# TensorE's pairs of the four expert layers: straight code with constant waits in place of a loop of eight pairs

### What does this kernel compute?

```python
# layers 0 and 2 (F = 256), one expert per token
for e in range(E):
    gate = jnp.where(tok2exp == e, weights, 0.0)
    h = jax.nn.gelu(xt @ W1[e], approximate=False) @ W2[e]
    out = out + gate[:, None] * h
# layers 3 and 6 (H = 512), two experts per token
def body(acc, params):
    w1, bb1, w2, bb2, ce = params
    h = jax.nn.gelu(jnp.einsum('bsd,dh->bsh', x, w1) + bb1, approximate=False)
    y = jnp.einsum('bsh,hd->bsd', h, w2) + bb2
    return (acc + ce[..., None] * y, None)
```

### What was edited?

TensorE's loop over eight pairs and the code behind it become one Python loop over all pairs, which writes every pair out. Each wait compares with a constant in place of a value computed from the loop's register. The packed experts are read once for every eight of them, when the first of these is needed; before, they were read at the head of every turn of the loop, which also took two experts apart again, and once more within the turn. The matrix instructions and their order stay as they are. The loops of VectorE and ScalarE stay.

```diff
-            def turn(t, c, k, js=(0, 1)):
+            def turn(t):
 
-                pe.wait_ge(gathered[k % BODY], GATHERED[k % BODY][s["index"]] + 32 * (c + k // BODY) + 16 * len(js))
+                k, js = t % BODY, js_of(t)
+                pe.wait_ge(gathered[k], GATHERED[k][s["index"]] + 32 * (t // BODY) + 16 * len(js))
...
-            def up(t, k, e, js=(0, 1)):
+            def up(t, e):
 
-                r = k % 2
+                r, js = t % 2, js_of(t)
...
-            def down(t, k, e, js=(0, 1)):
+            def down(t, e):
 
-                r = k % 2
+                k, r, js = t % BODY, t % 2, js_of(t)
...
-            turn(0, 0, 0)
-            turn(1, 0, 1)
-            packs = [packed(0)]
-            up(0, 0, expert(packs, 0))
-            turn(2, 0, 2)
-            up(1, 1, expert(packs, 1))
-            with pe.Fori(0, loops) as c:
-                packs = [packed(PER * c)]
-                e = [expert(packs, 0), expert(packs, 1)]
-                for k in range(BODY):
-                    t = BODY * c + k
-                    turn(t + 3, c, k + 3)
-                    if PER * (k + 3) > BODY * len(packs):
-                        packs.append(packed(PER * c + len(packs)))
-                    e.append(expert(packs, k + 2))
-                    up(t + 2, k + 2, e[k + 2])
-                    down(t, k, e[k])
-            packs = [packed(PER * loops)]
-            e = [expert(packs, k) for k in range(rest)]
-            for k in range(rest):
-                t = BODY * loops + k
-                if k + 3 < rest:
-                    turn(t + 3, loops, k + 3, js_of(t + 3))
-                if k + 2 < rest:
-                    up(t + 2, k + 2, e[k + 2], js_of(t + 2))
-                down(t, k, e[k], js_of(t))
+            packs, experts = [], {}
+
+            def known(t):
+
+                if len(packs) * BODY < PER * (t + 1):
+                    packs.append(packed(len(packs)))
+                experts[t] = expert(packs, t)
+
+            turn(0)
+            turn(1)
+            known(0)
+            up(0, experts[0])
+            known(1)
+            turn(2)
+            up(1, experts[1])
+            for t in range(pairs):
+                if t + 3 < pairs:
+                    turn(t + 3)
+                if t + 2 < pairs:
+                    known(t + 2)
+                    up(t + 2, experts[t + 2])
+                down(t, experts.pop(t))
```

More of the change, by code:

```diff
@@ L664, in moe_tensor @@
             pairs = s["pairs"]
+            js_of = lambda t: tuple(range(tiles_of(K, t)))
             pe.wait_ge(*s.at("placed", 3))
@@ L735, in down @@
                 last.then_inc(s["down"], 1)
-            loops, rest = pairs // BODY, pairs % BODY
-            assert rest >= 3
-            js_of = lambda t: tuple(range(tiles_of(K, t)))
-            turn(0, 0, 0)
-            turn(1, 0, 1)
-            packs = [packed(0)]
-            up(0, 0, expert(packs, 0))
-            turn(2, 0, 2)
-            up(1, 1, expert(packs, 1))
-            with pe.Fori(0, loops) as c:
-                packs = [packed(PER * c)]
-                e = [expert(packs, 0), expert(packs, 1)]
-                for k in range(BODY):
-                    t = BODY * c + k
-                    turn(t + 3, c, k + 3)
-                    if PER * (k + 3) > BODY * len(packs):
-                        packs.append(packed(PER * c + len(packs)))
-                    e.append(expert(packs, k + 2))
-                    up(t + 2, k + 2, e[k + 2])
-                    down(t, k, e[k])
-            packs = [packed(PER * loops)]
-            e = [expert(packs, k) for k in range(rest)]
-            for k in range(rest):
-                t = BODY * loops + k
-                if k + 3 < rest:
-                    turn(t + 3, loops, k + 3, js_of(t + 3))
-                if k + 2 < rest:
-                    up(t + 2, k + 2, e[k + 2], js_of(t + 2))
-                down(t, k, e[k], js_of(t))
+            packs, experts = [], {}
[17 more added lines that the diff above has]
+                down(t, experts.pop(t))
         def moe_scalar(act, s, meanwhile=None, late=()):
```

### Where does the old version spend its time?

One profiled execution on the slowest core, in us unless ns is written; L12 is line 12 of the kernel. 1 busy time (PEld: TensorE's weight loads), 2 busy tenths in 40 slices (PEclk: granted clock), 3 DMA queues, 4 the chain that ended last, 5 costly groups with the idle time before them and its releaser, 6 DMA issues.

```text
span 1113.4 us, 20509 instructions
## 1 busy us (share of the span) xinstructions
PE 659.5 (59%) x5968; PEld 532.5 (48%) x5969; DVE 720.6 (65%) x2251; ACT 514.6 (46%) x1100; POOL 525.3 (47%) x562
## 2 busy tenths in 40 slices
PE   7015862489830488254599991487874589997000
PEld 7013641278820355253488881144554478886000
DVE  7884575889978355469265564499988645554222
ACT  3611333767450033053387881376773068785000
POOL 0006646487100462651666666545312266661775
PEclk9999985699855599555799996689795589999555
DMA  9502321000020133121133341111101023343222
GB/s 292 163 0 48 86 62 46 23 4 2 1 76 0 34 80 73 46 71 38 49 83 78 82 66 49 39 29 34 37 20 39 17 60 83 78 79 57 73 80 71
DMA packets 82165, 65.33 MB, mean 59 GB/s; under 512 B 10650, under 2 KB 73754, under 8 KB 82098
## 3 DMA queue, kind: packets, MB, share of 16 engines
q0 software_dynamic: 13728, 28.02, 11.7%
q1 hardware_dynamic: 68370, 36.49, 11.3%
HBM read 38.52 MB, written 25.95 MB: 58 GB/s over the span
## 4 chain that ended last, share of the span: by engine, by line
PE 34%; DVE 15%; POOL 9%; issue 9%; ACT 3%; another core or an unknown queue 3%; DMA 2%; POOLq 0%; ACTq 0%; DVEq 0%
POOL rt L1175 9%; PE bank L710 4%; PE bank L731 4%; PE bank L712 4%; PE bank L711 3%; PE bank L734 3%; PE bank L732 3%; DVE rt L902 2%; PE bank L694 2%; PE bank L473 1%; PE bank L1709 1%; PE bank L1673 1%; POOL turned L1154 1%; PE bank L725 1%
## 5 line engine op out<-in xcount | busy, mean ns | idle before, releaser
L1154 POOL DMA_INDIRECT turned<-xrows_moe,token x234 | 243.4, 1040 | 335.9 <-DVE token L995 211.5
L1175 POOL DMA_INDIRECT rt<-y_moe,slot_i x192 | 186.0, 969 | 148.1 <-DMA y_moe<-arena 57.3
L795 ACT ACTIVATE turned<-bank,b1T 128x256 f32<-128x256 f32 x312 | 122.1, 474 | 74.2 <-PE bank L712 56.5
L1025 DVE TENSOR_TENSOR turned<-turned 128x1024 bf16<-128x1024 f32 (+1 forms) x118 | 124.3, 1053 | 36.7 <-ACT turned L799 28.8
L731 PE MATMUL bank<-w2h,turned 128*128 x780 | 140.2, 222 | 6.4 <-issue 3.9
L710 PE MATMUL bank<-rt,w1h 128*128 128x256 bf16 (+1 forms) x468 | 126.7, 271 | 24.8 <-issue 9.9
L732 PE MATMUL bank<-w2h,turned 128*128 x780 | 140.0, 222 | 0.1
L1033 DVE COPY arena<-bank 128x256 f32<-128x256 f32 x118 | 50.0, 424 | 123.3 <-remote 79.2
L711 PE MATMUL bank<-rt,w1h 128*128 128x256 bf16 (+1 forms) x468 | 125.9, 269 | 0.3 <-issue 0.3
L712 PE MATMUL bank<-rt,w1l 128*128 128x256 bf16 (+1 forms) x468 | 125.7, 269 | 0.0
L1073 DVE SCALAR_TENSOR_TENSOR x<-rt,small,x 128x128 f32<-128x128 f32 x192 | 63.2, 349 | 95.5 <-DMA rt<-y_moe,slot_i 89.2
(11 more groups left out here) (307 smaller groups left out, 1668.0 us busy)
## 6 DMA issues: line engine op xcount, KB each, us to landing
y_moe<-arena SPq DMA_DIRECT2D x118, 128.0 KB
xrows_moe<-xn SPq DMA_DIRECT2D x8, 512.0 KB
turned<-xrows_moe,token POOLq DMA_INDIRECT x234
rt<-y_moe,slot_i POOLq DMA_INDIRECT x192
x<-in_x SPq DMA_DIRECT2D x4, 512.0 KB, 5.9
arena<-in_w SPq DMA_DIRECT2D x1, 2048.0 KB, 10.9
xn<-in_w SPq DMA_DIRECT2D x8, 256.0 KB, 4.5
xrows_moe<-arena SPq DMA_DIRECT2D x4, 512.0 KB
```

Source lines behind the costliest of these rows:

```text
L795: last = nc.scalar.activation(s["h32"][:, k % 2, o], bank[1 + 2 * (k % 2) + u // 2][:, W * (u % 2):W * (u % 2) + W], ACT.Gelu, bias=b1T[:, ...
L1025: nc.vector.tensor_tensor(s["hl16"][:, k % 4], s["h32"][:, r], s["hh"][:, k % 4], ALU.subtract)\
L1154: nc.gpsimd.indirect_dma_start(out=s["xs"][:, 2 * (t % BODY) + j], out_offset=None, in_=s["xdram"], in_offset=bass.IndirectOffsetOnAxis(ap ...
L1175: nc.gpsimd.indirect_dma_start(out=ytok[:, at % TOK], out_offset=None, in_=s["ydram"], in_offset=bass.IndirectOffsetOnAxis(ap=slot_i[:, k, ...
```

### How long did it take before?

| | |
|---|---|
| time, median of 3 | 1056.74 us (1056.01 to 1058.04) |
| span of the profiled execution | 1113.4 us |
| busy in that span | PE 659.5 us (59%), PE weight loads 532.5, DVE 720.6 (65%), ACT 514.6 (46%), POOL 525.3 (47%) |
| chain that ended last | PE 34%, DVE 15%, POOL 9%, issue 9%, ACT 3% |
| instruction queues | 33 packets with 0.54 MB, 34 packets with 0.28 MB |

### What happened to the run time?

The kernel now needs 1.4% less time.

The changed kernel takes 1041.26 us (median of 4 runs, 1040.74 to 1044.00) against 1056.38 us (median of 4, 1055.80 to 1058.04): ratio 0.9858, 95% interval 0.9841 to 0.9876. It is 15.1 us faster, 1.4%.

A forecast was written before the change was run, and what follows sets the result against it. TensorE was taken to bound the pairs of layers 3 and 6, paying its sequencer's waste in full. Gains of 5 us (layer 6), 4 (layer 3) and 2 to 3 (layers 0, 2) sum to 11 to 12: 1045.5 us, range 1038 to 1054.

The forecast's parts named there:

- Layers 3 and 6 give 9 us: TensorE bounds these pairs, so its sequencer's waste at four crossings per layer goes: 5 us in layer 6, 4 in layer 3.
- some of the gain might be the profiler's own: Part of the 11 to 12 us sum may come from the profiled execution being longer than a timed one; no size given.
- 1.3 us from it for each crossing: Gain at each step to the loop's head or out of it; layer 6 has four, 4 x 1.3 = 5 us.
- Layers 0 and 2 give 2 to 3 us, since other engines bound part of these pairs: Two crossings in each layer, one gap 0.89 us; other engines bound part of the pairs, so together 2 to 3 us.
- The branch, the second reading and the two experts cost 1.0 us; of the waits I count 0.3 us: Per loop turn in layer 6: 1.0 us at the last pair; 0.3 us gained of 1.4 us over the pairs before.
- Straight code has to be fetched anew and the fetches come late: Rival: fetches behind gathers' packets stall each of 118 pairs 0.4 us, 47 us back, about 1092 us; slower by over 0.2%: 0.08.

### Why was the prediction right?

It said 1045.5 us with a range of 1038 to 1054, and faster with a chance of 0.86; the measured 1041.3 us is faster and inside the range. The direction and the kind of cause were right, that work of TensorE's sequencer around the loop is taken away and nothing comes in its place. How near the sum came was luck: its term for layers 3 and 6 was twice too large and that for layers 0 and 2 about four times too small, and the two made up for each other.

**The main cause.** In the kernel before, TensorE's sequencer had no time to spare in layers 0 and 2: each weight address is computed in a register, experts are taken out of a packed integer, and the loop added waits against computed values, a second reading of the pack at the head of each turn, and the branch. The changed kernel removes these three, and 10.3 us of its gain come from layers 0 and 2, 4.3 us from layers 3 and 6. With the waits put back alone, straight code gave back 4.8 us; with the second reading alone, 3.4 us; with both, 10.7 us of 15; the remaining 4.3 us belong to the loop form itself and were not taken apart further. That these costs show only because the sequencer is full is seen by taking all the expert work out: then the loop of eight pairs took 1036.2 us and the straight code 1036.6 us, no difference that can be measured.

**"Layers 3 and 6 give 9 us."** They gave 4.3 us (straight code there alone: 1050.7 us against 1055.0). The reasoning held: TensorE bounds these pairs, and they went to an even 2.99 us. The size was off since the turn of the loop was read from one execution that took 1113.4 us against a timed 1056. In a second profile, of 1052.9 us, a turn loses 0.8 us, not 2.4. The prediction noted that some of the gain might be the profiler's own, but took 1.3 us from it for each crossing (the step from one turn of the loop to the next, or out of it) nevertheless; the changed kernel saved 0.6.

**"Layers 0 and 2 give 2 to 3 us, since other engines bound part of these pairs."** This step failed: straight code there alone gave 10.3 us (1044.7 against 1055.0). A pair there has 26 matrix instructions against 42 in layers 3 and 6, where twelve of them are twice as wide, but nearly as many address computations (16 against 17), and two experts to take out instead of one. So the sequencer, not the matrix work and not another engine, paced it. Over layer 0 TensorE's matrix instructions were busy 46.9 us of 57.2, and only 34.9 us for the same instructions without expert work, since they then start closer together. The next limit is the gathers of rows by GpSimd, one every 1.25 us when it does not wait, 2.5 us a pair. The layer held 3.0 us a pair before and 2.7 after. Before, five gathers of layer 0 waited for TensorE, 3.1 us in all, and after the change none did. So another engine does bound these pairs, but only once the loop is gone: in straight code all the expert work together is worth no more than 0.4% (1036.6 us without it), and the reads of the packs alone as much (1037.0 us with all of them ahead of the first pair).

**"The branch, the second reading and the two experts cost 1.0 us; of the waits I count 0.3 us."** The order is not borne out. The waits against register values, thought small, cost no less than the second reading as far as can be told (4.8 and 3.4 us, each plus or minus about 3). The reading of a pack stops TensorE for 0.6 us in layers 0 and 2; in layers 3 and 6 the second reading by itself changed nothing (115.2 and 115.5 us, the pairs at 2.99 us). A branch by itself is cheap where the sequencer has time: 12 crossings fell within the measurement's 2 to 3 us. The Trainium skill, "Advanced Engine Details and Errata", section Control Flow Timing, gives about 0.1 us for a compare with a branch. Twelve of them would be 1.3 us by that figure, an estimate that these runs neither contradict nor can confirm.

**"Straight code has to be fetched anew and the fetches come late."** No row stood behind the 0.4 us a pair that was put on this, and it did not happen where it could be seen best: in layer 6 the pairs are 2.99 us apart from the fifth to the last but one in straight code, though instructions brought in rose from 0.54 to 0.92 MB. The Trainium skill, "Runtime: NRT & Kernel Launch", section Instruction fetch mechanics, names a risk of the loop instead: a taken branch to code that is no longer held stalls the engine until it is fetched. With the loop of eight pairs no such fetch took place: the kernel brought in 33 packets of instructions against 56 of straight code. With a body of sixteen pairs the trace agrees with the page at one crossing, in layer 3: 5.2 us of stall in the profiled execution, at whose start the body came in a second time. In layer 6 of that kernel, and in a second kernel with such a body, neither was seen.

### What carries over to other kernels?

Where an engine's instructions are short, count what its sequencer does for each of them: register arithmetic for addresses, waits against computed values, reads of run-time values. These cost little while the engine's own work is longer (the pairs of 2.99 us here) and show where it is not. Look also for the limit that stands next, here the gathers at 2.5 us a pair: it ends what can be gained. Straight code buys the sequencer time; moving reads of run-time values to where the engine waits anyway bought another 0.35% here (1037.0 against 1040.5 us). And compare a profile's span with the timed median before any duration is taken from it: a profile 5% longer than the timed runs showed the loop's cost three times too large.

### What was not expected of the hardware?

A long loop body may or may not have to be brought in again. Of the kernel with a loop of sixteen pairs, layer 3 brought it in twice and stalled for 5.2 us, layer 6 did not; the kernel with such a loop in layers 3 and 6 alone did so in neither. What decides it was not tested.

The granted clock of TensorE fell behind the idle time at the loop's head. In layer 0 of the kernel before, behind the idle 1.27 us, it went from 1.00 to 0.80 and 0.61 of full speed, that is partly to the lower level of 1.2 GHz, and came back (columns: stretch, length, busy times, clock, DMA share, GB/s):

```profile
118.00:121.50 3.50, 2.23 (x24) 1.51 (x24) 1.85 (x5) 1.08 (x2) 2.59 (x4) 1.00 0.36 90
121.50:124.60 3.10, 2.89 (x26) 1.98 (x27) 1.45 (x3) 1.08 (x2) 2.49 (x3) 0.80 0.42 106
124.60:127.40 2.80, 2.80 (x29) 2.50 (x27) 1.87 (x4) 0.78 (x2) 1.58 (x3) 0.61 0.39 89
127.40:131.00 3.60, 2.83 (x31) 2.01 (x28) 1.90 (x5) 1.39 (x3) 2.25 (x3) 1.00 0.31 76
```

The kernel with the loop kept in layers 0 and 2 alone shows the same (0.77 and 0.65 behind 1.26 us), and the changed kernel has 1.00 over the whole of layer 0. That the gap alone does it is not shown: in the loop without expert work, waits of 1.41 and 1.91 us for gathers left the clock at 1.00. The cost in the pairs was small: the two behind the gap took 3.11 and 2.78 us, and 2.82 and 2.88 us, at a clock of 1.00, in straight code with the waits and the second reading put back.

Code far from the change moves single runs by some us as well: between layers 0 and 2, in code that no kernel here changed, the profiles have from 213.6 to 220.3 us. The clock varies there too, but does not explain the order. Over the same 21 us of that code it was 0.66 in the longest (the kernel with a loop of sixteen pairs), 0.73 in the changed kernel (215.8 us), and 0.58 in a second profile of the changed kernel (216.8 us). Costs of 2 us or less can therefore not be told apart here by one profile.
